# First attention: one row maximum over a pair of heads in a two-bank tile, in place of two

**Profiler page.** One profiled execution on the slowest core, in us unless ns is written; L12 is line 12 of the kernel. 1 busy time (PEld: TensorE's weight loads), 2 busy tenths in 40 slices (PEclk: granted clock), 3 DMA queues, 4 the chain that ended last, 5 costly groups with the idle time before them and its releaser, 6 DMA issues. The chain is left out here.

```text
span 3917.6 us, 60844 instructions
## 1 busy us (share of the span) xinstructions
PE 3408.2 (87%) x21095; PEld 2093.4 (53%) x21148; DVE 2881.1 (74%) x6442; ACT 1905.4 (49%) x3463; POOL 1587.4 (41%) x1031
## 2 busy tenths in 40 slices
PE   5999999887999997577757888888886999999987
PEld 3666666555777763344433433343333666666653
DVE  7888888555777767433328999999997777777765
ACT  2555556324665652122227777777773333333325
POOL 2311111452221210488848888888883011111112
PEclk9999999998999998789878999999998999999999
DMA  6333332004444424233333333232331222222211
GB/s 152 93 89 88 88 89 66 1 1 108 99 99 106 98 64 139 52 43 43 44 67 98 92 107 99 94 91 77 103 93 56 90 86 87 88 87 87 88 58 44
DMA packets 244836, 318.41 MB, mean 81 GB/s; under 512 B 46706, under 2 KB 158036, under 8 KB 233893
## 3 DMA queue, kind: packets, MB, share of 16 engines
q1 hardware_dynamic: 210612, 293.22, 27.2%
q0 software_dynamic: 22528, 17.32, 3.4%
q10 hardware_dynamic: 11392, 3.97, 0.5%
HBM read 256.13 MB, written 57.08 MB: 80 GB/s over the span
## 5 line engine op out<-in xcount | busy, mean ns | idle before, releaser
L574 DVE TENSOR_REDUCE a_Mx<-a_Sx 128x2 f32<-128x512 f32 (+1 forms) x1024 | 590.3, 618 | 173.7 <-PE a_Sx L626 128.0
L2215 POOL TENSOR_TENSOR a_inp<-a_dtu,a_Bs 128x1024 f32<-128x1024 f32 x256 | 598.7, 2363 | 28.2 <-DVE a_h L2493 18.1
L2493 DVE TENSOR_TENSOR_SCAN a_h<-a_dA,a_inp 128x1024 f32<-128x1024 f32 x256 | 581.3, 2282 | 33.3 <-ACT a_dA L2376 29.1
L2621 PE MATMUL a_Y<-a_hc,g_ident 128*128 128x512 f32 x1024 | 491.3, 608 | 1.4 <-DVE a_hc L2505 0.6
L347 POOL TENSOR_TENSOR a_rest<-a_qk,a_parts 128x512 f32<-128x512 f32 x64 | 75.3, 1177 | 916.9 <-ACT a_parts L399 916.9
L2376 ACT ACTIVATE a_dA<-a_dtA,a_A 128x512 f32<-128x512 f32 x512 | 331.0, 682 | 138.4 <-DVE a_h L2493 137.5
L413 ACT ACTIVATE a_Pr<-a_SA 128x512 f32<-128x512 f32 x512 | 305.1, 596 | 167.8 <-DVE a_SA L524 79.6
L623 PE MATMUL a_Sx<-att_Kp,att_Qp 96*128 96x256 bf16 (+1 forms) x2048 | 346.1, 261 | 42.1 <-DMA att_Qp<-a_crows 18.2
L1962 ACT ACTIVATE f_sg<-f_GB 128x512 f32<-128x512 f32 x272 | 162.7, 598 | 436.2 <-PE f_GB L2038 436.1
L2088 PEld LDWEIGHTS f_OUT<-g_routed_wd,f_hm 128*128 128x128 f32 x2176 | 280.6, 191 | 123.8 <-issue 90.5
L2621 PEld LDWEIGHTS a_Y<-a_hc,g_ident 128*128 128x128 f32 x1024 | 198.0, 195 | 218.5 <-issue 215.8
(11 more groups left out here) (482 smaller groups left out, 6984.9 us busy)
## 6 DMA issues: line engine op xcount, KB each, us to landing
a_Bs<-a_brows SPq DMA_DIRECT2D x256, 256.0 KB, 3.3
f_Cs<-f_crows SPq DMA_DIRECT2D x512, 128.0 KB, 2.9
att_Qp<-a_packing SPq DMA_DIRECT2D x192, 192.0 KB
att_Kp<-a_packing SPq DMA_DIRECT2D x192, 192.0 KB
a_packing<-a_parts SPq DMA_DIRECT2D x64, 384.0 KB
a_Cs<-a_brows SPq DMA_DIRECT2D x48, 256.0 KB, 4.9
a_packing<-a_parts SPq DMA_DIRECT2D x64, 128.0 KB
g_x<-x SPq DMA_DIRECT2D x8, 512.0 KB, 7.3
```

The lines of the kernel that those rows point to most:

```text
L574: nc.vector.tensor_reduce(Mx[(k + 2 - (j < LATE)) % 2][:, t, 2 * jj:2 * jj + 2], Sx[t][:, 0:2 * wd].rearrange("p (h q) -> p h q", h=2), AX ...
L2215: nc.gpsimd.tensor_tensor(inp[n % Q][:], dtu[k][:], Bs[n % Q][:].unsqueeze(1).to_broadcast([P, CH, GT]), ALU.mult).then_inc(s["mulB"], 1)
L2493: nc.vector.tensor_tensor_scan(h[n % 2][:].rearrange("p c q -> p (c q)"), dA[m % 2][:].rearrange("p c q -> p (c q)"), inp[n % Q][:].rearra ...
L2621: nc.tensor.matmul(Y[c][:], ident[:], hc[i % Q][:, c], start=(i == 0), stop=(i == N - 1))\
```

**Old kernel.**

- time, median of 3 runs: 3902.66 us (3902.37 to 3905.19)
- span of the profiled execution: 3917.6 us
- TensorE matmuls busy: 3408.2 us (87%)
- VectorE busy: 2881.1 us (74%)
- ScalarE busy: 1905.4 us (49%)
- GpSimd busy: 1587.4 us (41%)
- row maxima of both attentions, L574 on VectorE: 590.3 us in 1024 operations
- of these in the first attention: 512 operations, from about 55 to 685 us of the span

**Task.**

```python
# B, S, D = 32, 256, 128; H = 16, dh = 8
q = (hidden_states @ Wq + bq).reshape(B, S, H, dh)
k = (hidden_states @ Wk + bk).reshape(B, S, H, dh)
v = (hidden_states @ Wv + bv).reshape(B, S, H, dh)
scores = jnp.einsum('bqhd,bkhd->bhqk', q, k) / math.sqrt(dh)
scores = scores + bias[None]              # rel_bias by bucket of distance
attn = jax.nn.softmax(scores, axis=-1)    # subtracts the row maximum over k
context = jnp.einsum('bhqk,bkhd->bqhd', attn, v).reshape(B, S, D)
...
x = x + _L0_attn_ref(_layernorm(x, axis=-1), ...)   # not causal
x = x + _L0_ffn_ref(...)
x = x + _L1_attn_ref(...)                           # causal, same kernel function
x = x + _L1_ffn_ref(...)
...
```

**Change tried.** For the first attention the two banks Sx0 and Sx1 become the two halves of one tile, and VectorE reduces both in one operation over 128 partitions x 1024 columns with 2 x 2 maxima as its result. `red_done` counts once for a pair of heads. TensorE waits for it once per pair, before it writes the first half, and for the reduction of the whole pair before. The second (causal) attention keeps its two operations and its waits.

```diff
-        Sx = [sc.ps(f"Sx{i}", [P, 2 * S]) for i in range(2)]
+        Sboth = sc.ps("Sx", [P, 2, 2 * S])
+        Sx = [Sboth[:, i] for i in range(2)]
+        REDUCED = 16 if causal else 8
...
-                    wait(v, s["red_done"], 16 * bb + 16)
+                    wait(v, s["red_done"], REDUCED * (bb + 1))
...
-                        if (x_ if j >= LATE else m):
+                        if not causal and (x_ if j >= LATE else m):
+                            wait(v, s["mx_mm"], 16 * bb + 2 * jj + 2)
+                            nc.vector.tensor_reduce(
+                                Mx[(k + 2 - (j < LATE)) % 2][:, :, 2 * jj:2 * jj + 2],
+                                Sboth[:].rearrange("p t (h q) -> p t h q", h=2), AX.X, ALU.max
+                            ).then_inc(s["red_done"], 1)
+                        if causal and (x_ if j >= LATE else m):
                             for t in range(TB):
                                 wait(v, s["mx_mm"], 16 * bb + (2 * jj + t + 1))
                                 wd = P * (t + 1) if causal else S
...
                     for t in range(TB):
                         n = 16 * b + 2 * j + t
-                        wait(pe, s["red_done"], n - 1)
+                        if causal:
+                            wait(pe, s["red_done"], n - 1)
+                        elif t == 0:
+                            wait(pe, s["red_done"], 8 * b + j)
                         wd = P * (t + 1) if causal else S
                         both = Sx[t][:, 0:2 * wd].rearrange("p (u q) -> p u q", u=2)
```

**After the run.** New time over old: 1.0095, so slower.

The kernel after the change took 3940.82 us (3937.02 to 3945.28, 4 runs), the kernel before on the same chip 3902.51 us. The ratio is 1.0095 (95% interval 1.0081 to 1.011): 38.3 us slower. The prediction was 3928 us in a range of 3896 to 3960 us.

A forecast was written before the change was run, and what follows sets the result against it. TensorE was taken to set the pace in the first attention. Handover stalls of 0.9 us a batch over 32 batches made 29 us slower, a little of it given back: 3928 us, range 3896 to 3960 us.

The forecast's parts named there:

- TensorE sets the pace, VectorE is close behind: First attention: in 200 us TensorE is busy for 194.9 us and VectorE for 178.1, with VectorE waiting for TensorE.
- The fused reduction costs about 1.2 us, in place of 1.29: VectorE's row maxima, first attention: about 1.0 ns a column, saving at most 0.09 us for each of 256 pairs, 23 us.
- At the turn of a batch TensorE stalls for about 0.3 us: TensorE's next maxima started at 412.88; now it must wait until 413.06 and some 0.1 us for the signal.
- One such stall in three of the four slot pairs of a batch, 0.3 us each, 0.9 us in all: First attention, where slots without a value product often can't hide the handover: 32 x 0.9 = 29 us slower.
- A little is given back where TensorE waited anyway: First attention: a little of the 29 us of stalls returns where TensorE was already waiting; no separate size given.
- The strongest way to the other side: VectorE's backlog sets pace through add_band and group finishes; most of 0.06 to 0.09 us a pair counts; over 0.2% faster: 0.12.

**Why the prediction was right in direction, and 13 us short.**

The forecast was 3928 us, 25 us more than before; the kernel took 3940.82 us, 38.3 us more. The main cause of the 38.3 us is the longer handover of the score banks between TensorE and VectorE. VectorE now begins only when both banks are written, and TensorE writes again only when both are read. With these two waits put into the kernel before, and its two reductions of 512 columns left as they were, it took 3941.77 us against 3902.62 us, 39.2 us more, as much as the change itself. The Trainium skill (PSUM — Partial Sum Buffer, Summary: rules for kernel authors) says to target a different bank when reading while a matmul runs, and to guard by bank. The kernel before did this, and in these traces it was also the faster way: with a guard for each bank TensorE filled one while VectorE read the other, and a batch took 19.70 us; with one guard over both it took 20.58 us.

- **TensorE sets the pace, VectorE is close behind: held.** With the change, TensorE waits for VectorE in two places of each batch, and a regular batch grows by 0.88 us. A kernel after the change whose reduction read half the columns, and so took 0.60 us less of VectorE for each pair than the two of before, took 3898.41 us: with some 154 us less of VectorE's time it was only 4.2 us faster than the kernel before.
- **The fused reduction costs about 1.2 us, in place of 1.29: held.** It took 1.22 us. Extending the price by column from the 320- and 512-column operations (490 and 684 ns) worked.
- **At the turn of a batch TensorE stalls for about 0.3 us: held.** Its maxima of slot 0 start 2.17 us after those of slot 7, where it was 1.89 us before: 0.28 us. The forecast came from laying the new waits over one stretch of the timeline of before: writing ends, plus 1.2 us, plus the signal (0.1 us in the forecast, 0.06 us in the trace), against the time at which TensorE came back.
- **One such stall in three of the four slot pairs of a batch, 0.3 us each, 0.9 us in all: this step failed in its parts.** There are two stalls, 0.28 us at the turn of the batch and 0.58 us between slots 3 and 4. The second is longer because both waits bite there. With two reductions and TensorE's coarse wait alone (3917.19 us) the distance grew by 0.28 us there; with both waits (3941.77 us) it grew by 0.64. The sum, 0.88 us a batch or 28 us in 32 batches, came out close to the forecast's 29 us by offsetting errors, which is luck. The timeline of all eight slots of a batch would have shown which two are tight.
- **"A little is given back where TensorE waited anyway": wrong, and with what the sum left out, the reason for being short.** Nothing came back, and the four batches that are not regular lost about 13 us in the trace, where four times 0.88 would be 3.5. The first batch, in whose first slots TensorE has no softmax work to put into the handover, took 21.1 us in place of 17.5, 3.6 us more. The last two batches lost 2.8 us together. The fifth lost 6.5 us, 5.6 of them over the regular loss: the shift in phase brought VectorE's normalisation of x, 0.60 us before, beside GpSimd's operations with two inputs, where it took 2.76 us, and TensorE's granted clock was 0.50 in the 4 us behind it. With GpSimd's work put 2.7 us later the batch went from 26.19 to 21.14 us and the kernel took 3935.41 us.
- **The strongest way to the other side, that VectorE's backlog sets the pace and the kernel takes about 3885 us: fell**, with the kernel after at 3940.82 us, with the half-read kernel at 3898.41 us and with VectorE idle ahead of the fused reductions for 30.9 us in 200, where it was 13.3 us before. What VectorE does with its time matters less than when it starts. With two reductions and only their start delayed until both banks were written the kernel took 3928.01 us, 25.4 us more, and 0.35 us of each batch was lost through ScalarE: later bias, later exponential, later scores. The forecast has no such path. It costs nothing in the kernel after, where TensorE itself starts slot 0 later: from there to slot 1 it takes 3.36 us, and took 3.34 before.

**What to carry to other kernels.**

Before two operations on alternating buffers are merged into one, write down the handover: how much later does the reader start, how much later does the writer get its first buffer back, and what other work lies between. Here 0.07 us saved for each pair stood against a start 0.33 us later and a return of the first bank about 0.9 us later (0.33 us, and the 0.54 us by which 1.22 us is longer than the 0.68 us of the first half), and the tight places of one batch's timeline decide, not the busy shares. Then look at the first batch, where no other work covers the handover, and at one-time work on other engines that the shift may meet.

**What the runs showed of the hardware that was not expected.**

Where nothing else fills the handover, at the start of the pipeline, its full length can be read off. After the change a pair takes 2.18 us from maxima to maxima:

```profile
74.81 0.39 PE L634 MATMUL a_Sx<-att_Kp,att_Qp 96*128 96x256 bf16 x2 [1.27 <-DVE a_Mx L574]
...
75.71 1.22 DVE L574 TENSOR_REDUCE a_Mx<-a_Sx 128x4 f32<-128x1024 f32 x1 [0.95 <-PE a_Sx L641]
76.99 0.39 PE L634 MATMUL a_Sx<-att_Kp,att_Qp 96*128 96x256 bf16 x2 [0.87 <-DVE a_Mx L574]
```

That is 0.90 us to write both banks and begin to read, 1.22 us to read them and 0.06 us until TensorE starts. In the same place before, four reductions of 512 columns ran back to back in 2.61 us, or 1.3 us a pair:

```profile
73.09 2.61 DVE L574 TENSOR_REDUCE a_Mx<-a_Sx 128x2 f32<-128x512 f32 x4
```

GpSimd got in VectorE's way, but not with every operation. VectorE's two normalising operations took 0.60 us beside a GpSimd operation with one input (0.79 us in the run with GpSimd's work put later), and 2.76 us beside two with two inputs. VectorE's addition to x, with both inputs in SBUF, took 0.22 us beside the one kind (in that same run) and 1.08 us beside the other. The Trainium skill (SBUF — State Buffer, SBUF: two separate sides) describes a port pair shared by GpSimd's operations and those of VectorE that have two SBUF inputs or run in a 2-port mode as "an exclusive lock, not a bandwidth split". The 2.76 us agree with a block of that kind: the operations ended 0.08 us after GpSimd's last, which ended at 167.66. The 0.60 and 0.22 us beside the operation with one input show no such block, and there the measurement decides.

The stall that this caused in the kernel after was followed by a low clock. The stretches of 4 us around it (PE, PEld, DVE, ACT, POOL, granted clock, DMA share, GB/s):

```profile
164.00:168.00 4.00, 1.63 (x21) 0.72 (x19) 4.00 (x4) 0.00 (x0) 3.50 (x3) 0.98 0.65 139
168.00:172.00 4.00, 3.56 (x16) 2.19 (x16) 2.07 (x4) 2.73 (x6) 0.00 (x0) 0.50 0.00 0
172.00:176.00 4.00, 4.00 (x23) 2.91 (x26) 2.89 (x9) 2.26 (x5) 0.62 (x1) 0.66 0.01 4
```

TensorE was busy for 1.63 of 4 us, then ran at a granted 0.50, the lower of its two levels (1.2 GHz), and was back at full clock by 176 us. How much of the 5.6 us is GpSimd's and how much the clock's can be estimated from the runs that put only waits into the kernel before. In their fifth batch too VectorE met GpSimd's operations with two inputs, but the clock stayed at 1.00. With TensorE's wait VectorE's operations there took 2.3 us longer than elsewhere, and the batch was 2.3 us over the regular ones (22.29 against 20.00); with VectorE's wait these were 2.1 and 2.0 us (22.35 against 20.30), with both 3.1 and 3.2 us (23.87 against 20.71). In the kernel after they took 3.0 us longer (2.76 in place of 0.60 us, and an addition to x 1.08 in place of 0.22), but the batch was 5.6 us over. An estimate from these figures is that 3.0 of the 5.6 us are VectorE's wait and 2.6 us go with the low clock; no run changed the clock alone.
